# Gather over 18 digits: two additions on GpSimd and a sum of six, in place of one addition and a sum of nine

## The diff under test

The 18 digits are taken as three thirds of six. GpSimd adds the third third to the second, waits for that, and adds the sum to the first. VectorE sums six digits instead of nine. In the passes that only run if a partition has more edges than slots, nothing changes.

```diff
@@ in the GpSimd program
             def fold(g, u):
                 pool.wait_ge(product_step, 2 * g + 2)
-                nc.gpsimd.tensor_tensor(product[u][:, :, :, 0:NT // 2], product[u][:, :, :, 0:NT // 2], product[u][:, :, :, NT // 2:NT],
-                                        ALU.add).then_inc(folded, 1)
+                third = [product[u][:, :, :, i * NT // 3:(i + 1) * NT // 3] for i in range(3)]
+                nc.gpsimd.tensor_tensor(third[1], third[1], third[2], ALU.add).then_inc(fold_step, 1)
+                pool.wait_ge(fold_step, g + 1)
+                nc.gpsimd.tensor_tensor(third[0], third[0], third[1], ALU.add).then_inc(folded, 1)
@@ in select, VectorE program
                         dve.wait_ge(folded, g + 1)
-                        V.reduce_sum(e_val[:, bass.ts(g, GRP), :], product[u][:, :, :, 0:NT // 2], AX.X).then_inc(selected, 1)
+                        V.reduce_sum(e_val[:, bass.ts(g, GRP), :], product[u][:, :, :, 0:NT // 3], AX.X).then_inc(selected, 1)
```

More of the change, by code:

```diff
@@ L325, in build @@
         sums_read = sem("sums_read")
-        folded = sem("folded")
+        folded, fold_step = sem("folded"), sem("fold_step")
         eps_ready, variance_ready, root_ready = sem("eps_ready"), sem("variance_ready"), sem("root_ready")
```

## The program it belongs to

```python
h = (x_flat @ W_gat).reshape(M, HEADS, NUM_EXPERTS)
a_src = (h * att_src).sum(-1)
a_dst = (h * att_dst).sum(-1)
e = leaky_relu(a_src[src] + a_dst[dst], negative_slope=0.2)
ee = jnp.exp(e - e_max[dst])
alpha = ee / (denom[dst] + 1e-16)
msg = h[src] * alpha[:, :, None]
agg = segment_sum(msg, dst, num_segments=M)
```

## Where the time went without the edit

| quantity | value |
|---|---|
| median time | 643.64 us |
| profiled execution | 641.72 us |
| its span in the profile | 639.8 us |
| PE busy | 404.5 us (63%) |
| DVE busy | 436.8 us (68%) |
| ACT busy | 266.6 us (42%) |
| POOL busy | 80.8 us (13%) |
| first and last fold start | 352.30 and 386.50 us |

### Profiler output for the unedited kernel

One profiled execution on the slowest core, in us unless ns is written; L12 is line 12 of the kernel. 1 busy time (PEld: TensorE's weight loads), 2 busy tenths in 40 slices (PEclk: granted clock), 3 DMA queues, 4 the chain that ended last, 5 costly groups with the idle time before them and its releaser, 6 DMA issues.

```text
span 639.8 us, 7143 instructions
## 1 busy us (share of the span) xinstructions
PE 404.5 (63%) x2268; PEld 232.6 (36%) x2269; DVE 436.8 (68%) x1094; ACT 266.6 (42%) x541; POOL 80.8 (13%) x56
## 2 busy tenths in 40 slices
PE   5995536749030216965055983985295898966997
PEld 3123335223020214323054762653131566764332
DVE  0888977998989866979963899994756265642000
ACT  2002225544740042542021885761544546553554
POOL 0000631210030000011000564540001000000000
PEclk9998655957655575987575996998699779985999
DMA  8900000000000000000000000000000000000001
GB/s 348 393 2 0 1 0 1 2 1 0 0 2 0 0 1 0 1 2 1 0 0 0 2 0 0 0 1 3 0 0 2 0 1 0 2 2 0 1 13 25
DMA packets 7343, 12.83 MB, mean 20 GB/s; under 512 B 4112, under 2 KB 4112, under 8 KB 6928
## 3 DMA queue, kind: packets, MB, share of 16 engines
q1 hardware_dynamic: 7312, 12.45, 5.2%
HBM read 11.84 MB, written 0.59 MB: 19 GB/s over the span
## 4 chain that ended last, share of the span: by engine, by line
PE 36%; DVE 21%; issue 8%; ACT 4%; POOL 3%; POOLq 0%; DVEq 0%; ACTq 0%
PE ps L1518 5%; PE ps L1791 4%; PE ps L1536 4%; DVE SA L1145 4%; PE ps L1905 3%; PE ps L1924 3%; POOL G L404 3%; DVE SA L1146 3%; PE ps L1496 2%; DVE SA L1148 2%; PE ps L1702 2%; PE ps L1914 2%; PE ps L1693 1%; DVE st L757 1%; DVE XC L758 1%
## 5 line engine op out<-in xcount | busy, mean ns | idle before, releaser
L484 ACT ACTIVATE G<-ps,weights_sb 128x384 f32<-128x384 f32 x96 | 50.3, 578 | 40.6 <-PE ps L1521 29.8
L1496 PE MATMUL ps<-weights_sb,X 128*128 128x128 f32 x63 | 15.2, 425 | 64.9 <-DVE X L777 64.9
L1518 PE MATMUL ps<-XF,weights_sb 64*128 64x384 f32 x192 | 47.5, 579 | 0.3 <-DVE st L1100 0.3
L1702 PE MATMUL ps<-weights_sb,SA 128*128 128x128 f32 x54 | 11.1, 358 | 55.2 <-DVE SA L1148 55.2
L452 ACT ACTIVATE T<-XC 128x384 f32<-128x384 f32 x27 | 13.9, 520 | 74.8 <-DVE XC L758 74.6
L1536 PE MATMUL ps<-G,weights_sb 128*64 128x384 f32 x192 | 42.6, 523 | 1.4 <-ACT G L484 1.4
L1791 PE MATMUL ps<-G 128*128 128x360 f32 x96 | 35.0, 508 | 10.8 <-POOL G L416 10.7
L1496 PEld LDWEIGHTS ps<-weights_sb,X 128*128 128x128 f32 x63 | 12.5, 225 | 66.3 <-issue 43.1
L1484 DVE TENSOR_TENSOR H<-ps,H 128x384 f32<-128x384 f32 x3 | 1.7, 558 | 49.8 <-PE ps L1543 49.8
L928 DVE TENSOR_TENSOR gam<-gam,digit_values 128x864 bf16<-128x864 bf16 (+1 forms) x30 | 31.5, 1096 | 0.0
L1765 PE MATMUL ps<-parts,ring 128*128 128x72 bf16 (+1 forms) x288 | 28.2, 251 | 4.4 <-ACT ring L624 4.0
(11 more groups left out here) (401 smaller groups left out, 1006.0 us busy)
## 6 DMA issues: line engine op xcount, KB each, us to landing
gam<-gammaT SPq DMA_DIRECT2D x2, 2048.0 KB, 13.2
G<-edges SPq DMA_DIRECT2D x2, 1024.0 KB, 11.9
weights_sb<-weights SPq DMA_DIRECT2D x1, 1385.0 KB, 15.8
weights_sb<-weights SPq DMA_DIRECT2D x1, 955.5 KB, 13.2
weights_sb<-weights SPq DMA_DIRECT2D x1, 900.0 KB, 12.0
weights_sb<-weights SPq DMA_DIRECT2D x1, 867.0 KB, 12.2
out<-H SPq DMA_DIRECT2D x6, 96.0 KB, 1.8
XF<-xT SPq DMA_DIRECT2D x1, 512.0 KB, 4.1
```

Of the source, the lines that this page charges most:

```text
L484: nc.scalar.activation(held_hidden(n, b), hidden_bank(n, b), func, bias=bias[:, j:j + 1]).then_inc(g_ready[m], 1)
L1496: last = nc.tensor.transpose(ps[:, c, j * P:(j + 1) * P], blk(src, BC * c + j), ident)
L1518: last = MM(hidden_bank(n, b), w(w1, own[b])[:, j * P:(j + 1) * P], XF[own[b], at], start=True, stop=gate is None)
L1702: last = MM(ps[:, c, j * P:(j + 1) * P], x[:, at:at + P], m, start=i == 0, stop=i == len(pairs) - 1)
```

## Measured

About level: a run takes 0.46% more time than it did.

The changed kernel took 646.41 us as a median, against 643.58 us for the kernel before in the same comparison: ratio 1.0046, 95% interval 1.0026 to 1.0066, so 1.7 to 4.2 us more. The profiled execution took 644.96 us, with a span of 642.8 us.

What follows compares the result with a forecast made beforehand. The prediction took a TensorE and ScalarE loop, 1.47 us a group, to pace the gather unchanged; the last fold's 0.46 us more and last reduction's 0.13 less give +0.3 us: 644.0 us, range 643.3 to 646.2.

Steps and rivals of the forecast that it cites:

- What sets the pace before: In the gather, a loop of TensorE and ScalarE takes 2.93 us for two groups, 1.47 a group; VectorE stands outside.
- The step that failed: In the gather, the chain fold, reduction, masks, fold over two groups sums to about 2.8 us, under 2.93.
- 0.62 us for 240 elements: GpSimd's addition in the fold: 2.14 ns an element and about 0.11 us fixed, so about 0.62 us.
- The wait between the additions: On GpSimd, the dependent second addition of a fold follows the first by 0.1 us.
- The 0.05 us to start the next fold: On GpSimd, 0.05 us between folds, which with a fold of 1.34 us makes 1.39 us a group.
- The end: After the gather's last group, the last fold grows by 0.46 us and the last reduction shrinks by 0.13: +0.3 us.
- The strongest way to the other side: GpSimd's additions cost 0.70 us, their wait 0.15; GpSimd paces the gather at 1.6 us a group, 647.0 us; slower 0.30.

## Review

### Why the prediction was wrong

**The outcome.** The change made the kernel 0.46% slower (0.26 to 0.66%), 2.8 us; forecast were +0.4 us, no change worth measuring, and 646.2 us at most, which the 646.41 measured passes. The main cause is the wait for the longer fold, 1.41 us instead of 0.88. It closed a loop through GpSimd and VectorE: the fold of a group (GpSimd's additions), its sum (VectorE's `select`), the masks of the second group after it (VectorE's two multiplications), and their fold. One round of this loop moves two groups on, and in every second round the branch at the end of VectorE's loop stands in it too. Two rounds, four groups, took 6.27 us, against 5.86 for twice the 2.93 us that two groups took before. From the first fold to the edge weights the stage grew by 2.56 us, 2.16 in this pace and 0.40 behind the last fold. With each sum put one group later, at the same work on all engines, groups came 1.489 us apart (1.487 before) and the kernel took 643.46 us, no measurable difference from before; with VectorE's loop written out they came 1.483 us apart and it took 643.51 us.

**What sets the pace before was read rightly.** The prediction had TensorE and ScalarE pacing the gather at about 1.47 us a group, with VectorE outside. The shorter sum alone, on the kernel before, left the pace at 1.487 us and the time where it was (ratio 0.9996, 0.9977 to 1.0014); of its 3.0 us, 2.2 show up in VectorE's wait for the gathers.

**The step that failed** is the sum for the other loop: fold, sum, masks, fold over two groups was put at about 2.8 us, under the 2.93 of TensorE and ScalarE, so that steady groups would keep their pace. Measured in a round without a branch: fold 1.41, from its end to the sum 0.15, from the sum's start to the next mask 0.32, the masks 0.96, from them to the next fold 0.08, together 2.92 us. That is 0.1 more than forecast, and just what TensorE and ScalarE take: no slack was left, where about a tenth had been counted on.

**A term was missing.** The prediction had no branch in the loop. When the wait for the fold ends last, the branch comes after it: 0.75 us from the sum's start to the next mask instead of 0.32, 0.43 us once in four groups, with 1.7 us of idle time in all in front of the masks. It made every second round 3.35 us. Either part alone would have cost nothing in the steady pace. A round of 2.92 us without the branch did not, as the kernel with the loop written out shows. And with the old fold a round with the branch would have taken 0.88 + 0.15 + 0.75 + 0.96 + 0.08 = 2.82 us, an estimate from the same rows, still under 2.93; the kernel before had the branch and kept its pace. The Trainium skill gives about 108 ns for a compare-and-branch ("Advanced Engine Details and Errata", Control Flow Timing). By that alone the round with the branch would have been 3.03 us, an estimate from that page. The trace has four times as much at the end of this loop, which holds register work besides the branch, and 0.32 us from the branch to the next instruction of VectorE's sequencer; the measurement decides.

**A term was mis-sized.** Two rows, 360 elements in 879 ns and 2048 in 4496, gave 0.11 us fixed and 0.62 us for 240 elements. It measured 0.664 us, and a fold pays it twice. From 360 to 240 elements the slope is 215 / 120 = 1.8 ns an element, which leaves about 0.23 us that did not shrink with the elements. Both sizes have 40 short inner rows a partition, and no run shows whether this part is paid by the instruction or by the row. The wait between the additions was 0.08 us, near the 0.1 forecast. The 0.05 us to start the next fold was read from no row; where folds followed each other without a wait, they started 1.36 to 1.37 us apart, near the forecast 1.39.

**The end was nearly right.** Forecast +0.3 us from the last fold to the edge weights; measured 1.87 against 1.47 us, +0.40.

**The strongest way to the other side** had GpSimd itself too slow, 1.6 us a group, and 647.0 us. The time was near (646.4 us, 1.581 us a group), but by luck, since the mechanism was another: after the change GpSimd idled 0.58 + 0.15 us in every four groups, and with the sums one group later the same additions kept up at 1.489 us.

### What to carry to other kernels

Before a step is made longer, close every loop that runs through it, with waits, starts and loop ends as terms: an engine that idles part of the time can still stand in a loop whose slack is a tenth of a microsecond. If the step has to be longer, give its consumer one more stage of distance where a buffer is free: here one more group between mask and sum, with no more work, took the loss of the stage from 2.56 back down to the 0.4 us at its end. And work taken from an engine that waits anyway (3 us of sums here) buys nothing.

### What was not expected of the hardware

The same loop end on VectorE cost nothing or 0.43 us, by where it fell. From the start of its branch to the next instruction of the sequencer the trace has 0.32 to 0.38 us in every kernel that has the loop. With the sums one group later the branch started 0.52 us before the sum, while a mask still ran, and no idle time is laid to it. In the changed kernel the sum just before the branch waited for GpSimd, the branch started 0.10 us after it, and the next mask came 0.75 us after the start of the sum, at 0.40 and at 0.53 us of sum alike.

GpSimd's addition of 240 elements a partition cost 75% of one of 360, not two thirds (0.664 against 0.879 us). The Trainium skill says of the same operation ("GPSIMD Engine Reference", Elementwise — side-by-side cycle accounting) that 2048 elements take 4497 ns, about 2.6 cycles an element. The trace agrees at that size (4496 ns, the mean of a multiplication and an addition). At the small sizes of this loop about a third of the time did not shrink with the elements, and splitting one addition into two dependent ones raised a fold from 0.88 to 1.41 us.
